# AdaLN block on eight cores: inputs of the head loaded in another order, modulation rows in working banks, and the last segment's attention output moved by TensorE

**Profile.** The page is one execution under the profiler, slowest core; times in us unless marked ns, Lnnn a source line. Parts: engine busy times, 40 slices in busy tenths (PEclk is TensorE's granted clock), DMA queues, the critical chain, the costliest instruction groups (busy, mean ns, idle before and its releaser), DMA issues. The chain is left out here.

```text
span 389.7 us, 7802 instructions; the slowest of 8 cores (385.3 to 389.7 us)
## 1 busy us (share of the span) xinstructions
PE 338.6 (87%) x2591; PEld 228.4 (59%) x2591; DVE 278.2 (71%) x542; ACT 252.4 (65%) x390; POOL 205.9 (53%) x323
## 2 busy tenths in 40 slices
PE   0589879899989999999999999899999889757982
PEld 0578434445535465667557767566776657656851
DVE  5532478578676884835979958897998598887860
ACT  1614978999979998956867787655847665222320
POOL 8601355604054628664995686686584466461620
PEclk9996989999999999999999999999999999986997
DMA  7938463524445013435324420001011001100001
GB/s 187 303 82 180 92 152 76 109 61 87 138 111 176 1 23 75 82 67 137 72 45 98 114 61 12 5 27 37 9 32 46 2 9 35 31 0 27 3 0 63
DMA packets 27573, 27.95 MB, mean 72 GB/s; under 512 B 8678, under 2 KB 19588, under 8 KB 27524
## 3 DMA queue, kind: packets, MB, share of 16 engines
q1 hardware_dynamic: 27524, 27.36, 28.5%
HBM read 10.30 MB, written 2.11 MB: 32 GB/s over the span
## 5 line engine op out<-in xcount | busy, mean ns | idle before, releaser
L1279 ACT ACTIVATE prob<-psS 128x1024 f32<-128x1024 f32 (+2 forms) x160 | 146.2, 941 | 32.7 <-PE psS L1795 19.6
L1093 POOL TENSOR_SCALAR_AFFINE_SELECT prob<-prob 128x128 f32<-128x128 f32 (+1 forms) x176 | 66.9, 407 | 66.0 <-ACT prob L1279 65.5
L1752 PE MATMUL psW<-wgu,xqT 128*128 128x352 f32 x384 | 76.7, 347 | 9.8 <-DVE tanh_g L1569 6.2
L1815 PE MATMUL psY<-prob,v_ones 128*17 128x256 f32 (+1 forms) x960 | 80.2, 429 | 5.3 <-POOL prob L1093 5.0
L1752 PEld LDWEIGHTS psW<-wgu,xqT 128*128 128x128 f32 x384 | 64.7, 199 | 18.6 <-issue 10.1
L1795 PE MATMUL psS<-qst,kst 64*128 64x256 f32 (+1 forms) x480 | 64.3, 355 | 2.3 <-ACT prob L1279 1.8
L1795 PEld LDWEIGHTS psS<-qst,kst 64*128 64x128 f32 x480 | 36.3, 185 | 43.2 <-issue 24.5
L1815 PEld LDWEIGHTS psY<-prob,v_ones 128*17 128x17 f32 x960 | 18.5, 96 | 37.2 <-POOL prob L1093 14.1
L844 DVE SCALAR_TENSOR_TENSOR arena<-arena,by_blocks 128x704 f32<-128x704 f32 (+1 forms) x30 | 31.6, 1053 | 1.0
L1752 PE MATMUL psW<-hT,wqkv 128*128 128x512 f32 x96 | 28.6, 439 | 2.8 <-DVE hT L1478 2.8
L1150 POOL TENSOR_TENSOR arena<-arena,h_scales 128x64 f32<-128x64 f32 (+1 forms) x30 | 26.6, 886 | 2.4
(11 more groups left out here) (150 smaller groups left out, 513.1 us busy)
## 6 DMA issues: line engine op xcount, KB each, us to landing
kst<-parts_k SPq DMA_DIRECT2D x48, 128.0 KB, 2.4
qst<-parts_q SPq DMA_DIRECT2D x48, 128.0 KB, 2.5
x_norm<-x SPq DMA_DIRECT2D x4, 512.0 KB, 5.3
x_res<-x SPq DMA_DIRECT2D x8, 256.0 KB, 3.0
out<-x_res SPq DMA_DIRECT2D x8, 256.0 KB, 2.1
y_all<-y_raw SPq DMA_DIRECT2D x48, 32.0 KB
prob<-w_mod SPq DMA_DIRECT2D x1, 1024.0 KB, 11.0
rows<-mod_dram SPq DMA_DIRECT2D x4, 256.0 KB, 5.1
```

The source lines that it names most:

```text
L1093: ins = nc.gpsimd.affine_select(out=tile, in_=tile, compare_op=ALU.is_ge, fill=0.0, base=0, pattern=[[0, places], [1, P]], channel_multipl ...
L1279: nc.scalar.activation(weights(n, sg, g, kb, r), score_banks(n, sg, g, kb, r), ACT.Exp, scale=D ** -0.5).then_inc(exped, 1)
L1752: last = nc.tensor.matmul(out_ap, *((a, w) if weight_moves else (w, a)), start=(i == 0), stop=(i == len(todo) - 1))
L1815: last = nc.tensor.matmul(psY[j * M:j * M + D + 1, off:off + w], v_ones[:, kb, g * GH + j, :], weights(n, sg, g, kb, r)[:, t, i * w:(i + 1 ...
```

**Timings so far.**

| | us |
|---|---|
| median of 3 runs | 392.2 (391.31 to 393.18) |
| the profiled execution, its own time | 391.59 |
| the profiled execution, span of its slowest core | 389.7 |
| spans of the eight cores | 385.3 to 389.7 |
| TensorE matmuls busy | 338.6 (87%) |
| VectorE busy | 278.2 (71%) |
| ScalarE busy | 252.4 (65%) |
| GpSimd busy | 205.9 (53%) |

**Reference program.**

```python
mod = (_silu(c) @ wmod).reshape(c.shape[0], 6, 1, -1)      # c 16x256, wmod 256x1536
sa, ca, ga, sb, cb, gb = (mod[:, i] for i in range(6))
ga = (2 * (ga >= 0) - 1) * jnp.maximum(jnp.abs(ga), 0.25)  # gb likewise
h = _layernorm(x) * (1 + ca) + sa                          # x 16x1024x256, float32
x = x + ga * attn(h)       # 16 heads of 16, causal softmax, w_attn, b_attn, w_proj, b_proj
h = _layernorm(x) * (1 + cb) + sb
x = x + gb * ffn(h)        # silu(gate) * up, 704 wide; each linear quantises both sides to FP4
                           # in blocks of 16 along the contracted axis
```

**Patch.** In the head, the biases are asked for first, then x and the first third of the modulation weights; `w_attn`, the other modulation weights and `w_proj` are asked for once x has landed. The other modulation weights go to the still unused `y_all`, and their products to working banks of PSUM instead of the scores' banks. Some clearing on GpSimd moves to later stages, and a small multiplication is folded into the next operation.

In the last segment of 256 queries, the four DMAs of `y_all`, the narrow reciprocal, its DMA and the shuffle fall away. For each pair of groups TensorE multiplies `y_raw` with selection matrices, which GpSimd builds from the identity; one pair of matmuls puts the heads in their rows, the other puts each head's sum in all its 16 rows. VectorE takes the reciprocal of these 128x256 sums from PSUM and multiplies. The sums still go to `y_sums` by DMA for a final check.

The order of the stages is a new one on all engines; of `ORDER` the first and last line of TensorE are shown (y is `y_place`, p the projection, v values, g, u and d the gate, up and down products, h the transposes ahead of d).

```diff
-        "TTqqmrjVVossqssvsqsvrTvTvssVssvssvrsvsvqssvwssqvrvswssvVssvvswrvswssvqssvvssqsvssvTswTsvswsvrswv"
...
-        "hgrhssuvvdssvvxpvvssghussvvguvrsshvgssvvusvvsguvvssdhxvvhgugduhhgupgudxhhgugudhhgugudhhdhhcd"),
...
+        "TTqqmjVVrossqssvssqvTrvTsvsVsssvsvrssvvqssvsswqvvrsswvssVvsswvvrsswsvsqsvvssqsvssvsTswswvsTvwvwr"
...
+        "uhgrsvvsusvvsyxdssvvpssghvvurguvssvhgssvvugssvvuvvssdxhvvhygugdhhupgugduxhchgugudhhgugudhhdhhd"),
...
     add('sp', 0, 'load_x', (0,))
+    add('sp', 0, 'load_attn', (), [('sp', 0, 'load_x', 0)])
...
-    add('act', 0, 'split_attn', (), [('sp', 0, 'load_x', 0)])
+    add('act', 0, 'split_attn', (), [('sp', 0, 'load_attn')])
...
+        if (b, hf) == (B - 1, NH - 1):
+            add('pool', b, 'places_of_y', (), [('dve', b, 'h_T', cc, hf) for cc in range(CC)])
...
-                    area = [exp_units[number - 2]] if number >= 2 else [('dve', 0, 'rows_T')]
+                    area = [exp_units[number - 2]] if number >= 2 else [('dve', 0, 'mod_cols')]
...
+            placed = sg == NSEG - 1
+            before = last_out[-2] if placed and g else last_out[-1] if last_out else None
             add('act', b, 'y_out', (g, sg), [('pe', b, 'values', sg, g,
-                last_block(sg))] + ([('sp',) + last_out[-1][1:]] if last_out else []))
+                last_block(sg))] + ([('sp',) + before[1:]] if before else []) + (know(('pe', b, 'y_place',
+                0)) if placed and g >= 2 else []))
             last_out.append(('act', b, 'y_out', g, sg))
-            add('sp', b, 'y_out', (g, sg), [('act', b, 'y_out', g, sg), ('pool', 0, 'late_consts')] + know(*(('pe',
-                b - 1, 'proj', p) for p in range((q + many) // (2 * P)))))
+            if placed:
+                if g % 2:
+                    add('pe', b, 'y_place', (g // 2,), [('act', b, 'y_out', g, sg), ('pool', b, 'places_of_y')],
+                        bank_until=('dve', b, 'y_norm', g // 2, sg))
+                add('sp', b, 'y_out', (g, sg), [('act', b, 'y_out', g, sg)])
+                if g % 2:
+                    add('dve', b, 'y_norm', (g // 2, sg), [('pe', b, 'y_place', g // 2)] + know(*(('pe', b - 1,
+                        'proj', p) for p in range((q + many) // (2 * P)))))
+                continue
...
+        y_places = h_full[:, :, :].rearrange("p c q -> p (c q)")[:, 0:2 * 3 * GH * D].rearrange("p (i n) -> p i n", i=2)
...
-        raw_mod = prob_flat[:, 0:CC * MODS * C].rearrange("p (k n) -> p k n", k=CC)
+        raw_cols = prob_flat[:, 0:CC * 2 * C].rearrange("p (k n) -> p k n", k=CC)
+        raw_rows = y_all[:, :, 0:(MODS - 2) * C]
...
+        ps_late = bank(0, "mod_rows")[:, 0:(MODS - 2) * CC * B].rearrange("p (k c b) -> p k c b", k=MODS - 2, c=CC)
+        ps_bias = bank(0, "mod_rows")[:, HALF - CC:HALF]
+        ps_row_mods = bank(0, "rows_T")[0:B * ROWS * CC, 0:P]
...
             sp.dma_start(cond, c).then_inc(loaded["c"], 16)
+            sp.dma_start(bias_rows[0:3 * CC, 0, :], b_attn.rearrange("(k p) -> k p", p=P)).then_inc(loaded["biases"], 16)
+            sp.dma_start(bias_rows[3 * CC:4 * CC, 0, :], b_proj.rearrange("(k p) -> k p", p=P)).then_inc(loaded["biases"], 16)
...
-                mod = w_mod.rearrange("(k p) n -> p k n", p=P)
-                sp.dma_start(raw_mod[:, :, 0:2 * C], mod[:, :, 0:2 * C]).then_inc(loaded["mod_cols"], 16)
-                sp.dma_start(bias_rows[0:3 * CC, 0, :], b_attn.rearrange("(k p) -> k p", p=P)).then_inc(loaded["biases"], 16)
-                sp.dma_start(bias_rows[3 * CC:4 * CC, 0, :], b_proj.rearrange("(k p) -> k p", p=P)).then_inc(loaded["biases"], 16)
+                sp.dma_start(raw_cols, w_mod[:, 0:2 * C].rearrange("(k p) n -> p k n", p=P)).then_inc(loaded["mod_cols"], 16)
+
+            def load_attn(n):
+
+                sp.wait_ge(x_loaded[0], 16)
                 sp.dma_start(raw_attn, w_attn.rearrange("(k p) n -> p k n", p=P)).then_inc(loaded["wattn"], 16)
-                sp.dma_start(raw_mod[:, :, 2 * C:MODS * C], mod[:, :, 2 * C:MODS * C]).then_inc(
+                sp.dma_start(raw_rows, w_mod[:, 2 * C:MODS * C].rearrange("(k p) n -> p k n", p=P)).then_inc(
                     loaded["mod_rows"], 16)
                 sp.dma_start(wproj[:, :, :], w_proj.rearrange("(k p) n -> p k n", p=P)).then_inc(loaded["wproj"], 16)
...
-                for j in range(GH):
-                    row = (g % 2) * GH * D + j * D
-                    sp.dma_start(y_all[row:row + D, g // 2, tokens], y_raw[j * M:j * M + D, 0:many]).then_inc(y_moved, 16)
-                sp.dma_start(y_sums[:, i % (NSEG * NG), 0:sum_cols(sg)], y_raw[D:P:M, 0:many]).then_inc(y_moved, 16)
+                    wait_bank(sp, written, 0, ("mod_rows",))
+                if sg < NSEG - 1:
+                    for j in range(GH):
+                        row = (g % 2) * GH * D + j * D
+                        sp.dma_start(y_all[row:row + D, g // 2, tokens], y_raw[j * M:j * M + D, 0:many]).then_inc(y_moved, 16)
+                sp.dma_start(y_sums[:, i % (NSEG * NG), 0:sum_cols(sg)], y_raw[D:P:M, raw_columns(g, sg)]
+                             ).then_inc(sums_kept[g % 2] if sg == NSEG - 1 else y_moved, 16)
...
-            cleared = Chain(pool, pads_cleared, 0)
-            for i in range(2):
-                cleared.add(nc.gpsimd.memset(raw_ffn[half_rows:P, (i * FFC + FFC - 1) * C:(i + 1) * FFC * C], 0.0)).done()
-
             places = Chain(pool, places_set, 0)
             places.add(nc.gpsimd.memset(kst[:, :, :, 0:HALF].bitcast(F32), 1.0)).done()
-            places.add(nc.gpsimd.memset(qst[:, :, :, :].bitcast(F32), 0.0)).done()
 
             def late_consts(n):
+                places.add(nc.gpsimd.memset(qst[:, :, :, :].bitcast(F32), 0.0)).done()
...
+            def places_of_y(n):
+
+                pool.wait_ge(h_lo, (n + 1) * NH * CC)
+                done = Chain(pool, y_places_made, n // B * 3)
+                done.add(nc.gpsimd.memset(y_places[:, :, :], 0.0)).done()
+                of_places = ident[:, :].rearrange("p (j m) -> p j m", m=M)
+                mid = slice(GH * D, 2 * GH * D)
+                done.add(nc.gpsimd.tensor_copy(y_places[:, 0, mid].rearrange("p (j d) -> p j d", d=D),
+                                               of_places[:, :, 0:D]))
+                done.add(nc.gpsimd.tensor_copy(y_places[:, 1, mid].rearrange("p (j d) -> p j d", d=D),
+                                               of_places[:, :, D:D + 1].to_broadcast([P, GH, D])))
 
...
+                at_least(act, y_moved, y_moved_to(i))
+                for k in range(2):
+                    at_least(act, sums_kept[k], (n // B * 2 + (sg == NSEG - 1 and g - k == 2)) * 16)
+                if sg == NSEG - 1 and g >= 2:
+                    wait_bank(act, written, n, ("y_place", 0))
+                elif i and i % (NSEG * NG) == 0:
+                    wait_bank(act, written, n - 1, ("y_place", 1))
+                nc.scalar.activation(y_raw[:, raw_columns(g, sg)], psY[:, 0:SEGMENTS[sg][2]], ACT.Copy).then_inc(y_out, 1)
...
-                                                    op0=ALU.add, op1=ALU.mult)).done()
-            made.add(nc.vector.tensor_scalar(cond_silu, cond_silu, 0.5, None, ALU.mult))
+                                                    op0=ALU.add, op1=ALU.mult))
             dve.wait_ge(cond_multiplied, 1)
-            made.add(nc.vector.tensor_copy(cond_T[:, :, :].rearrange("p c b -> p (c b)"), ps_cond))
+            made.add(nc.vector.tensor_scalar(cond_T[:, :, :].rearrange("p c b -> p (c b)"), ps_cond, 0.5, None, ALU.mult))
...
+                dve.wait_ge(cols_made, 2)
+                nc.vector.memset(psY[:, :], 0.0).then_inc(cols_made, 1)
...
+                if sg == NSEG - 1:
+                    done = Chain(dve, y_scaled, i * 2)
+                    done.done()
+                    wait_bank(dve, written, n, ("y_place", gg))
+                    wait_last(dve, n - 1, [("proj", p) for p in range(NPAIR)])
+                    many = SEGMENTS[sg][2]
+                    moved, sums = (bank(n, "y_place", gg)[:, k * many:(k + 1) * many] for k in range(2))
+                    done.add(nc.vector.reciprocal(recip_row[:, 0:many], sums)).done()
+                    ins = nc.vector.tensor_tensor(y_all[:, gg, tokens_of(sg)], moved, recip_row[:, 0:many], ALU.mult)
+                    done.add(ins)
+                    dve.wait_ge(y_scaled, i * 2 + 2)
+                    dve.sem_inc(bank_read(n, "y_place", gg), 1)
+                    return
...
-                    pe.wait_ge(rows_made, ROWS_OPS)
+                    pe.wait_ge(bias_made, 2)
...
-                    pe.wait_ge(rows_made, ROWS_OPS)
+                    pe.wait_ge(cols_made, 3)
...
+            def y_place(n, gg):
+
+                wait_bank(pe, read, n, free=("y_place", gg))
+                if gg == 0:
+                    pe.wait_ge(y_places_made, n // B * 3 + 3)
+                pe.wait_ge(y_out, y_unit(n, NSEG - 1, 2 * gg + 1) + 1)
+                many = SEGMENTS[-1][2]
```

(66 more changed lines are left out.)

80 lines of the change are left out of this document (44 added, 36 removed), and 12 rows, old and new, of the table STAGES.

**Outcome.** New time over old: 1.0067, so slower.

The changed kernel takes 395.25 us (median of 17 runs) against 393.18 us for the kernel before, run beside it (17 runs). The ratio is 1.0067, with a 95% interval of 1.0044 to 1.0089: slower by 0.67%. Four runs (407 to 422 us; three of the kernel before, one of the changed kernel) are left out of the ratio: in the last one the cores of one die were granted a clock of only 0.80 to 0.85.

What follows compares the result with a forecast made beforehand. TensorE was taken to set the pace over most of the span (87% busy), chains of waits at both ends; 392.2 - 2.5 (tail) - 0.7 (head), middle zero, gave 389.0 us, 8 in 10 between 385.3 and 393.0.

Steps and rivals of the forecast that it cites:

- Head, a net gain of 0.7 us: At the kernel's start, asking for biases and x first removes ScalarE's 1.21 us statistics wait; net gain 0.7 us.
- as much as 1.5 us later: In the head, the attention weights, asked for only when x has landed, can come up to 1.5 us later.
- The placing, four matmuls in 1.0 us: In the tail, TensorE does four matmuls of 256 columns per pair of head groups, about 1.0 us.
- The wide reciprocal, estimated at 1.9 us: In the tail, VectorE inverts 128x256 sums, estimated at 1.9 us from 6.7 ns a column.
- Normalised y some 6 us sooner: In the tail, without the transfers, narrow reciprocal and shuffle, normalised y would be there some 6 us sooner.
- Projection 1.2 us sooner: Last projection moves ahead of one gate and one up product (2.16 us), less 1.0 us placing: 1.2 us sure.
- Tail gain of 2.5 us: At the kernel's end, 1.2 us sure plus more if older tiles' work fills TensorE's waiting; put at 2.5 us.
- the filling that was hoped for: In the tail, work of older tiles might fill the 4.68 us for which TensorE waited before 343.41.
- Reordered middle, zero: Between head and tail, the new order of the stages was counted as zero gain.
- The strongest way to slower: Weights 1.5 us late, reciprocals in VectorE's chain, extra TensorE work: about 397 us; slower by over 0.5% had chance 0.16.
- Its VectorE part: In the slower case, the two wide reciprocals (3.7 us) fall into VectorE's chain of the last pair.
- Its TensorE part: In the slower case, eight placing matmuls add 2 us to TensorE where it is full, less the 2.16 us.

**Why the prediction was wrong.**

The forecast was 389.0 us, with a range up to 393.0; the kernel takes 395.25, against 393.18 for the one before in the same session. The forecast was 392.2 less 2.5 for the tail and 0.7 for the head. Neither gain came, and the head cost 1.4 to 2.3 us instead.

**Main cause: the new head.** With the old head put back alone in the changed kernel, the time falls from 395.25 to 393.0 us, which is a ratio of 0.9994 (0.9972 to 1.0016) to the kernel before, where the change has 1.0067 (1.0044 to 1.0089). With the old tail in both, the old head takes it from 393.93 to 392.5 us; those two intervals overlap. So the head's edits, taken together, are what made the kernel slower.

What they cost is mainly spread between cores. The time is that of the slowest of eight, and with the new head the slowest core is 3.3 to 3.6 us longer than the median core (the change; the change without the wait for x; the change with the old tail); with the old head put back it is 1.8 to 2.0, and in the kernel before 2.15 to 2.7. In the profiled run of the kernel before, a chain within the core (VectorE's small operations, which lasted until GpSimd's clearing ended, then the statistics of x at 10.21 us) held all cores until 16.03 us, while x landed unseen at 4.9 to 7.8 us and the weights were split at 10.9 to 12.0. The new head starts when x lands, at 5.3 us on some cores and 9.4 on another, and asks for the weights only then; the first transposes start anywhere from 14.6 to 18.8 us, with a median of 16.42, later than before. Nothing between the cores evens that out, and the metric takes the worst.

That uneven starts become uneven ends is supported, not shown. For it: x lands late on one core of each neighbouring pair, and over all executions that the ratios use, the spans of two such neighbours differ by 2.5 to 3.5 us on average in the six kernels with the new head and by 1.7 to 2.1 us in the four with the old one. In the profiled runs the four cores with the later x are longer than the others by 0.0 to 3.0 us with the new head (six kernels, 3.0 in the change) and by -1.4 to 0.5 us with the old one. Against it: without the wait for x ahead of the weights the transposes start within 1.6 us of each other (15.6 to 17.1 us), no further apart than in the profiled run with the old head and the old tail (16.03 to 17.60), and yet the slowest core is 3.3 us behind the median core, and the kernel gains only 0.2%, within the uncertainty; and with every placing matmul done twice, under the new head, the distance is 2.24 us, with starts from 15.2 to 19.1. So which line of the new head costs how much stays open; the early biases and the late clearing were undone only together with the wait.

The steps, one by one:

- **Head, a net gain of 0.7 us: the step that failed first.** It was argued from the slowest core of one execution, and it turned out a cost: 395.25 against 393.0 us with the old head. The wait of 1.21 us did go. But "as much as 1.5 us later" for the weights was too little: on the slowest core they are split at 14.39 us where the profiled core before had them at 10.89, 3.5 us later, while a core with an early x has them at 10.80. And the split now sets the start: with the new head the transposes begin 3.8 us after it on all 48 cores profiled. The other seven cores, with a head as even as 0.01 us, were not looked at.
- **The placing, four matmuls in 1.0 us: mis-sized by half.** Each such matmul in float32 stands as two rows in the trace, so the projection's "eight" are the four that its code has. A pair of groups takes 1.97 us, and there are two pairs: 3.9 us in all. The forecast's sum counted one pair, at half its price.
- **The wide reciprocal, estimated at 1.9 us: right,** 1.76 measured.
- **Normalised y some 6 us sooner: right.** From the end of the last copy it took 10.1 us before and 4.4 after, 5.7 sooner.
- **Projection 1.2 us sooner: two thirds of it.** From the end of the last copy to its start, medians of the cores: 10.27 us before, 9.47 after.
- **Tail gain of 2.5 us: the other step that failed; no gain was measured.** TensorE's idle time from the end of the last projection to the end of the span fell from 18.24 to 15.47 us (medians of the cores), so the filling that was hoped for did happen. But the work came on top: with the old head on both sides, placing instead of DMA took 2.4 us of idle time off TensorE and put 3.1 us of work on, so it traded waits for work nearly one for one: 393.0 us with the placing, 392.5 with the transfers. The kernel before with the placing and its tail order alone took 393.6, ratio 1.0018 (0.9996 to 1.0039). With the new head the transfers look 1.3 us better than the placing (393.93 and 395.25), but the intervals overlap. In all three comparisons the median core is longer with the placing and its tail order (by 0.4, 0.8 and 1.2 us), so a small loss from them is likely beside the head's.
- **Clock: not in the sum.** In the profiled run the time that TensorE is busy at half its clock (the lower of the two levels) rose from 19.24 to 22.98 us, a loss of 1.9 us; in the core shown the granted clock is 0.69 from 340 to 360 us. That run is not typical: over all executions that the ratios use, the mean granted clock of the cores is 0.968 in the change, 0.966 to 0.967 in the kernel before and 0.970 in the change with the old head, so it is not a lower clock on the whole that makes the change slower than the kernel before. The slowest core of the change is granted 0.007 less than the mean of the eight, that of the kernel before 0.003 to 0.004 less. So part of the slowest core's lag goes with its clock. The clock alone does not explain it: with the new head and the old tail the slowest core is granted only 0.004 less and lags by 3.45 us.
- **Reordered middle, zero: right.** With old head and old tail the new order and banks take 392.5 us, ratio 0.9991 (0.9965 to 1.0016).
- **The strongest way to slower** (late weights, two wide reciprocals and eight placing matmuls, for 397 us) had the weights 1.5 us late, and that part points at the head, though too small. Its VectorE part can't be the cause: the reciprocal is no longer than thought, and y is ready 5.05 us before the projection of it starts (334.59 and 339.64 on the slowest core). Its TensorE part is not the main cause: with the old head and all the placing matmuls the loss is gone. With every placing matmul done twice the kernel took 395.41 us, 0.2 us more, but as the median core grew by 1.7 us and the mean granted clock rose from 0.968 to 0.972, that run does not price the placing.

**What to carry to other kernels.**

Where the time is that of the slowest core, look at the start of the first real work on every core before touching the head: a chain within the core that hides uneven transfers may be worth keeping, and a head that starts "as soon as the data is there" can hand their unevenness to the metric. Before a profiled run's clock or idle time is made a cause, compare it with the other runs of the same kernel: one execution is a small sample. Moving work from transfers to TensorE near the end pays only by the idle time that it removes less the work that it adds, so count the matmuls as the trace counts them. When restoring part of an old order for an experiment, look through the trace for waits that neither kernel has before believing its time.

**What the runs showed of the hardware.**

**Of two neighbouring cores, one gets its first load later.** In the profiled executions of the changed kernel and of the five variants with its head, statistics of x start on one core of each pair (0 and 1, 2 and 3, 4 and 5, 6 and 7) at 5.9 to 6.3 us and on the other at 7.2 to 9.4: in all 24 pairs exactly one is late, now the even core, now the odd. In the kernel before, x lands with the same pattern (7.1 and 4.9 us, 5.1 and 7.8, 6.6 and 4.9, 4.9 and 7.6), unseen behind the statistics' start at 10.21. The Trainium skill, "HBM Reference", section "Specifications (TRN2)", says that the two cores of a domain share its bandwidth, each getting about half when both stream. That one core of each pair is late fits such a sharing; in these first microseconds it is not even: in the 24 pairs the statistics start 1.3 to 3.5 us apart. That the memory is the cause was not tried.

**A tiny VectorE operation can last as long as a GpSimd clearing.** With the old head a VectorE scaling of 2x256 elements takes 3.08 us, from 3.05 to 6.13, while GpSimd clears 128x4096 elements from 2.47 to 5.99; a copy of 8x128 elements takes 2.25 us, from 7.40 to 9.65, beside the next clearing, which ends at 9.59. On the core where the same copy starts at 9.62, behind the clearing, it takes 0.22 us. The Trainium skill, "SBUF — State Buffer", section "Who interferes with whom", says that a VectorE copy or scaling in one of the modes that use both ports, and a GpSimd operation, lock the shared ports against each other for a whole instruction. The trace agrees with such a lock; which mode the two operations ran in, no run here shows. In the kernel before the second clearing ends at 9.58 us on every core, and the statistics, which come behind that copy, start at 10.21 or 10.22 us on all eight.
